# A graph layer's edge stage: each 256-edge chunk fetched once into a ring of 25, read by register

### What is the reference?

```python
msg = jax.nn.relu(x[src] + edge_attr @ W_e + b_e)          # 40000 x 512, edge_attr is 40000 x 64
aggr = jax.ops.segment_sum(msg, dst, num_segments=1250)    # dst is sorted
h = (1.0 + eps) * x + aggr
h = silu(bn(h @ V1 + c1, g1, beta1))                       # 512 -> 1024
out = layernorm(x + silu(bn(h @ V2 + c2, g2, beta2)))      # 1024 -> 512
```

### Which lines change?

The edge stage now has two sequences. Chunks: 157 are gathered, loaded, transposed and projected, each once, into a ring of RC = 25 chunks. Steps: 176 as before; in step g ScalarE reads from a table the ring place of the step's chunk, rectifies from there into a separate ring of MSG = 4 messages, and TensorE sums from those. The source indices are made anew in chunk order (a load, four transposes, a copy). The edge features are loaded from the input itself and the padded copy is gone. The accumulators move to another place in SBUF, are filled in four transfers after the last tile, and ScalarE waits for these before its first rectification. The second weight matrix is loaded after the stage.

```diff
-RING = 24
+RC = 25
+MSG = 4
+TE = (E + P - 1) // P
...
-            def copy_edges(t):
-                part = slice(t * E // NT, (t + 1) * E // NT)
-                sp.dma_start(ea_pad[part, :].rearrange("(a b) c -> a (b c)", a=32),
-                             ea[part, :].rearrange("(a b) c -> a (b c)", a=32)).then_inc(S["ea_pad_in"], 16)
...
+            def edge_features(c):
+                if c >= 4:
+                    sp.wait_ge(S["ea_p"], c - 3)
+                if c < NC - 1:
+                    sp.dma_start(ea_g[:, c % 4, :].rearrange("p (k c) -> p k c", k=2),
+                                 ea[c * CE:(c + 1) * CE, :].rearrange("(k p) c -> p k c", p=P)).then_inc(ea_in[c % 4], 16)
+                else:
+                    sp.dma_start(ea_g[0:E - c * CE, c % 4, 0:ED], ea[c * CE:E, :]).then_inc(ea_in[c % 4], 16)
...
-            sp.wait_ge(S["scl_ready"], 1)
-            by_window(0, NT - 2)
             store_table(NT - 2, NT)
-            for t in range(NT - 2, NT):
-                sp.wait_ge(S["scl_ready"], t - NT + 4)
-                by_window(t, t + 1)
...
+            sp.wait_ge(S["scl_ready"], 3)
+            by_window(0, NT)
+            for c in range(4, NC):
+                edge_features(c)
...
+            sp.wait_ge(S["hh_p"], 2 * (NW // 4))
+            for b in range(F2 // P):
+                sp.dma_start(V2_sb[:, b, :], V2[b * P:(b + 1) * P, :]).then_inc(S["v2_in"], 16)
...
-            for t in range(T):
-                if t >= RING:
-                    pool.wait_ge(S["ag2_done"], t - RING + 1)
+            pool.wait_ge(S["src2_ready"], 1)
+            for t in range(TE):
+                if t % 2 == 0 and t // 2 >= RC:
+                    pool.wait_ge(S["m2_ready"], 2 * (t // 2 - RC + NW))
                 if t >= LEAD:
                     pool.wait_ge(S["t_ready"], t - LEAD + 1)
                     pool.sem_inc(S["gate"], 1)
                 g.indirect_dma_start(
-                    out=rows2[:, t % RING, :], out_offset=None, in_=x2_tab[:, :],
+                    out=rows2[:, t // 2 % RC, t % 2, :], out_offset=None, in_=x2_tab[:, :],
                     in_offset=bass.IndirectOffsetOnAxis(ap=src_idx[:, t:t + 1], axis=0),
-                ).then_inc(gath[t % RING], 16)
+                ).then_inc(gath[t % RING_A], 16)
...
-            def rectify_rows(t):
-                act.wait_ge(S["t_ready"], t + 1)
-                a.activation(rows2[:, t % RING, :], rows2[:, t % RING, :], ACT.Relu).then_inc(S["m2_ready"], 1)
-
-            for G in range(NG):
-                rectify_rows(2 * G)
-                if G + 2 < NG:
-                    edge_T(G + 2)
-                rectify_rows(2 * G + 1)
+
+            def rectify_rows(g, k, w):
+                act.wait_ge(S["t_ready"], min(2 * g + k + 1, TE))
+                need(act, S["ag2_done"], 2 * (g - MSG) + k + 1)
+                a.activation(msg[:, g % MSG, k, :].unsqueeze(1), rows2[:, bass.ds(w, 1), k, :], ACT.Relu).then_inc(S["m2_ready"], 1)
+
+            act.wait_ge(S["acc2_in"], 4 * 16)
+            act.wait_ge(S["tab_ready"], 3)
+            for g in range(NG):
+                w = act.value_load(place_i[0:1, g:g + 1], min_val=0, max_val=RC - 1)
+                rectify_rows(g, 0, w)
+                if g + 2 < NC:
+                    edge_T(g + 2)
+                rectify_rows(g, 1, w)
...
-            for G in range(NG):
-                project_rows(2 * G)
-                project_rows(2 * G + 1)
+            for G in range(NG):
+                for t in range(2 * G, min(2 * G + 2, TE)):
+                    project_rows(t)
                 if G + 2 < NG:
                     window_onehot(G + 2)
...
+            def sum_messages(g):
+                pe.wait_ge(S["o3_ready"], g + 1)
+                need(pe, S["acc2_done"], g - 2)
+                for k in range(2):
+                    pe.wait_ge(S["m2_ready"], 2 * g + k + 1)
+                    for b in range(2):
+                        m = tm.matmul(ps[b * WD:(b + 1) * WD, SUM_BANK[g % 3], 0:SB], onehot2[:, g % 4, k, :],
+                                      msg[:, g % MSG, k, b * SB:(b + 1) * SB], start=(k == 0), stop=(k == 1))
+                    m.then_inc(S["ag2_done"], 1)
```

More of the change, by code:

```diff
@@ L45 @@
 NPAD = EP - E
-PADP = max(d for d in range(1, P + 1) if NPAD % d == 0)
 PAD_DST = 4000
@@ L80, in gnn_kernel @@
         src_pad, dst_pad = dram("src_pad", [EP], I32), dram("dst_pad", [EP], I32)
-        ea_pad = dram("ea_pad", [EP, ED])
         pen_tab, rel_tab = dram("pen_tab", [NG, CE]), dram("rel_tab", [NG, CE])
@@ L100, in gnn_kernel @@
         drel = put(base, "drel", [P, T])
-        win_i, slot_i, off_i = (put(base, n, [1, NG], I32) for n in ("win_i", "slot_i", "off_i"))
+        win_i, slot_i, place_i = (put(base, n, [1, NG], I32) for n in ("win_i", "slot_i", "place_i"))
         PAR = (("ln1_g", ln1_g, FC), ("ln1_b", ln1_b, FC), ("att", att.rearrange("h c -> (h c)"), FC),
@@ L184, in gnn_kernel @@
         peq = put(rp, "peq", [HG, 2, CE])
-        padz = put(rp, "padz", [PADP, NPAD * ED // PADP])
         pads_i = put(rp, "pads_i", [4, NPAD // 4], I32)
@@ L223, in gnn_kernel @@
         hid = view(z_hid, "hid", [P, F1 // P, D])
-        rd = [z_xr]
-        acc2 = put(rd, "acc2", [P, NW, SB])
+        rd = [z_xr + FC * F1 * 4 + 1024]
         ea_g = put(rd, "ea_g", [P, 4, 2 * ED])
@@ L229, in gnn_kernel @@
         We2 = put(rd, "We2", [P, D])
[L230 to L233, removed]
+        onehot2 = put(rd, "onehot2", [P, 4, 2, WD])
+        assert rd[0] <= z_zr
+        rows2 = view(z_hT, "rows2", [P, RC, 2, D])
+        assert z_hT + RC * 2 * D * 4 <= z_xr + FC * F1 * 4
+        msg = view(z_zr + NT * D * 4, "msg", [P, MSG, 2, D])
+        assert MSG * 2 <= NT
+        src_rows_i = view(z_gat + (F1 // P + 4) * D * 4, "src_rows_i", [P, 2, CE], I32)
+        src_rows = view(z_gat + (F1 // P + 4) * D * 4 + 8 * CE, "src_rows", [P, 2, CE])
         V1_sb = view(z_hid, "V1_sb", [P, FC, F2])
         V2_sb = view(z_hid + FC * F2 * 4, "V2_sb", [P, F2 // P, D])
+        acc2 = view(z_hid + FC * F2 * 4, "acc2", [P, NW, SB])
+        assert z_hid + FC * F2 * 4 + NW * SB * 4 <= 229344
         uT = view(z_gat, "uT", [P, F2 // P, NP])
@@ L245, in gnn_kernel @@
         ps = ctx.enter_context(nc.psum_tensor("ps", [P, 8, D], F32))
-        names = """w_in1 par_in par2_in bc_in pad_in ea_pad_in cst cstv
+        names = """w_in1 par_in par2_in bc_in pad_in cst cstv
         ends_in ends_ready spread_p cols_ready row_p  tab_ready gcol_in lists_in lists_f lists_ready
@@ L254, in gnn_kernel @@
         w1_in w2_in x_zero z2_ready z2T h2T_ready f1_mm hid_ready f2_mm u_ready
-        x2_ready we_in v2_in ea_p ea_ready tw_done t_ready m2_ready o3_ready ag2_done acc2_done v_in
+        x2_ready src_rows_in src_rows_f src_cols src2_ready we_in v2_in ea_p ea_ready tw_done t_ready m2_ready o3_ready ag2_done acc2_done v_in
         scl_ready acc2_in hh_p hh_a hh_v u_mm u_cp bn_scaled silu_done y_mm y_cp yb_p yb_last v_ready norm_ready fin_act fin_ready
@@ L259, in gnn_kernel @@
         gath = [sem(f"gath{i}") for i in range(RING_A)]
-        assert RING == RING_A
         pen_in = [sem(f"pen_in{i}") for i in range(2)]
@@ L343, in _ @@
                 move_right(t)
-                copy_edges(t)
                 if t == NT - 3:
@@ L367, in _ @@
                                  pen_tab[NB * j + i, :].partition_broadcast(H)).then_inc(pen_in[i % 2], 16)
-            copy_edges(NT - 1)
             sp.wait_ge(S["sc_done"], 2 * NB)
@@ L384, in _ @@
                 sp.dma_start(W2_sb[:, f, :], W2[f * P:(f + 1) * P, :]).then_inc(S["w2_in"], 16)
+            for b in range(2):
+                n = min(P, NC - b * P)
+                sp.dma_start(src_rows_i[0:n, b, :], src_pad[b * P * CE:(b * P + n) * CE].rearrange("(c e) -> c e", e=CE)
+                             ).then_inc(S["src_rows_in"], 16)
             def store_table(t0, t1):
@@ L412, in _ @@
                 edge_features(G)
-            sp.wait_ge(S["scl_ready"], 1)
-            by_window(0, NT - 2)
             store_table(NT - 2, NT)
-            for t in range(NT - 2, NT):
-                sp.wait_ge(S["scl_ready"], t - NT + 4)
-                by_window(t, t + 1)
[L419 to L427, removed]
+            sp.wait_ge(S["scl_ready"], 3)
+            by_window(0, NT)
+            for c in range(4, NC):
+                edge_features(c)
+                if c % 8 == 0 and c // 8 <= FC:
+                    b = c // 8 - 1
+                    sp.dma_start(V1_sb[:, b, :], V1[b * P:(b + 1) * P, :]).then_inc(S["v_in"], 16)
+            sp.wait_ge(S["hh_p"], 2 * (NW // 4))
+            for b in range(F2 // P):
+                sp.dma_start(V2_sb[:, b, :], V2[b * P:(b + 1) * P, :]).then_inc(S["v2_in"], 16)
             for t in range(NT):
@@ L444, in _ @@
             g.memset(padz_i[:], 0).then_inc(S["cst"], 1)
-            g.memset(padz[:], 0.0).then_inc(S["cst"], 1)
```

(55 more changed lines are left out.)

### What did one profiled run look like?

The page is one execution under the profiler, slowest core; times in us unless marked ns, Lnnn a source line. Parts: engine busy times, 40 slices in busy tenths (PEclk is TensorE's granted clock), DMA queues, the critical chain, the costliest instruction groups (busy, mean ns, idle before and its releaser), DMA issues.

```text
span 1602.2 us, 29550 instructions
## 1 busy us (share of the span) xinstructions
PE 1486.2 (93%) x9056; PEld 829.8 (52%) x9056; DVE 992.9 (62%) x1868; ACT 769.3 (48%) x1671; POOL 806.9 (50%) x779
## 2 busy tenths in 40 slices
PE   6959999999999999889999997999999999989995
PEld 3437767777777777534444472333333333335553
DVE  7526889889889988843000042777777777773215
ACT  3316767777767777333002010555555555553312
POOL 2227888777777777230000002777777777760000
PEclk9978999999999999889999998999999999999998
DMA  6877777777778778601000015888888888870001
GB/s 226 257 205 224 219 217 229 221 216 228 224 218 227 220 233 237 251 1 66 1 0 0 0 59 127 254 258 251 250 250 250 237 237 238 238 201 1 0 0 64
DMA packets 153210, 273.74 MB, mean 171 GB/s; under 512 B 66250, under 2 KB 93282, under 8 KB 152352
## 3 DMA queue, kind: packets, MB, share of 16 engines
q0 software_dynamic: 56784, 188.63, 39.8%
q1 hardware_dynamic: 95776, 82.49, 17.7%
q10 hardware_dynamic: 496, 0.74, 0.1%
HBM read 255.55 MB, written 18.92 MB: 171 GB/s over the span
## 4 chain that ended last, share of the span: by engine, by line
PE 68%; DMA 18%; DVE 6%; issue 3%; POOL 2%; ACT 2%; SPq 1%; ACTq 0%; DVEq 0%; POOLq 0%
DMA rows<-x_tab,src_idx 9%; PE ps L1582 8%; DMA gat<-xl_tab,src_idx 8%; PE ps L1598 8%; PE ps L1489 7%; PE ps L1614 6%; PE ps L1623 6%; PE ps L1437 6%; PE ps L1445 5%; PE ps L1460 5%; PE ps L1681 4%; PE ps L1661 4%; PE ps L1424 3%; DVE rows L1233 2%; PE ps L1605 1%
## 5 line engine op out<-in xcount | busy, mean ns | idle before, releaser
L521 POOL DMA_INDIRECT gat<-xl_tab,src_idx x352 | 416.8, 1184 | 175.9 <-DMA xl_tab<-xl_sb 55.3
L558 POOL DMA_INDIRECT rows<-x_tab,src_idx x352 | 333.3, 947 | 113.5 <-issue 57.8
L752 ACT ACTIVATE rows<-rows 128x512 f32<-128x512 f32 x352 | 221.9, 630 | 208.1 <-DVE rows L1233 205.9
L1233 DVE TENSOR_TENSOR rows<-rows,ps 128x512 f32<-128x512 f32 x352 | 237.4, 685 | 114.7 <-DMA rows<-x_tab,src_idx 70.4
L639 ACT ACTIVATE zr<-ps 128x512 f32<-128x512 f32 x352 | 199.9, 596 | 106.1 <-PE ps L1445 105.4
L1088 DVE TENSOR_TENSOR gat<-gat 128x1024 f32<-128x1024 f32 x176 | 204.0, 1220 | 56.5 <-ACT gat L657 56.5
L1623 PE MATMUL ps<-rows,onehot 128*64 128x256 f32 x1408 | 203.6, 399 | 27.8 <-ACT rows L752 26.4
L1437 PE MATMUL ps<-ident_r,gat_r 128*128 128x128 f32 x1408 | 182.2, 250 | 44.1 <-DMA gat<-xl_tab,src_idx 43.9
L1614 PE MATMUL ps<-We,eaT 64*128 64x512 f32 x704 | 200.6, 647 | 0.0
L1437 PEld LDWEIGHTS ps<-ident_r,gat_r 128*128 128x128 f32 x1408 | 154.8, 146 | 71.9 <-issue 32.6
L1623 PEld LDWEIGHTS ps<-rows,onehot 128*64 128x64 f32 x1408 | 79.6, 136 | 206.4 <-DVE onehot L1209 90.2
(11 more groups left out here) (279 smaller groups left out, 1748.4 us busy)
## 6 DMA issues: line engine op xcount, KB each, us to landing
rel_all<-rel_tab SPq DMA_DIRECT2D x176, 128.0 KB
ea_g<-ea_pad SPq DMA_DIRECT2D x176, 64.0 KB
ea_pad<-in_edge_attr_dram SPq DMA_DIRECT2D x10, 1000.0 KB, 6.7
gat<-xl_tab,src_idx POOLq DMA_INDIRECT x352, 4.1
rows<-x_tab,src_idx POOLq DMA_INDIRECT x352, 3.9
W_sb<-in_L_gnn_W_dram SPq DMA_DIRECT2D x4, 1024.0 KB, 14.1
W_sb<-in_L_gnn_W_dram SPq DMA_DIRECT2D x16, 256.0 KB, 5.2
pen<-pen_tab SPq DMA_DIRECT2D x176, 8.0 KB
```

Of the source, the lines that this page charges most:

```text
L521: g.indirect_dma_start(out=gat[:, ring_of(i, u), :], out_offset=None, in_=xl_tab[:, :], in_offset=bass.IndirectOffsetOnAxis(ap=src_idx[:, ...
L558: g.indirect_dma_start(out=rows2[:, t % RING, :], out_offset=None, in_=x2_tab[:, :], in_offset=bass.IndirectOffsetOnAxis(ap=src_idx[:, t:t ...
L752: a.activation(rows2[:, t % RING, :], rows2[:, t % RING, :], ACT.Relu).then_inc(S["m2_ready"], 1)
L1233: v.tensor_tensor(rows2[:, t % RING, :], rows2[:, t % RING, :], ps[:, pr_bank[t % 4], :], ALU.add).then_inc(S["t_ready"], 1)
```

### What were the times without the change?

| | |
|---|---|
| time, median of 3 | 1602.46 us (1596.72 to 1605.62) |
| profiled execution: its time, its span | 1604.02 us, 1602.2 us |
| TensorE busy | 1486.2 us (93%) |
| VectorE, ScalarE, GpSimd busy | 992.9, 769.3, 806.9 us |
| first and last gather of the edge stage | start at 992.3 and 1434.0 us |
| last add to a window's accumulator starts | 1440.58 us |
| granted TensorE clock, 1100 to 1440 us | 1.00 of full speed |

### What did the forecast say?

GpSimd's gathers were taken to bound the edge stage, 2.5 us a chunk. The sum was 1602.5 - 49 + 28 - 7 + 5 = 1579.5 us; predicted 1579 us, range 1564 to 1592.

### Faster or slower?

Run time went down by 1.1%.

The changed kernel takes 1585.42 us (median of 4, 1582.22 to 1587.07) against 1602.37 us (median of 4): ratio 0.9887, 95% interval 0.9851 to 0.9923. The ratio is not the quotient of the two medians, which is 0.9894. That is 17 us faster, in the direction and within the range forecast, and 6 us above the forecast value.

The account below looks back on a forecast made before the run.

Parts of the forecast that it names:

- The main cause: Edge stage: 157 chunks gathered and projected while 176 steps stay; 49 us saved, 28 us come back, net -21 us.
- The 49 us for 39 gathers: Edge stage, GpSimd's pace-setting queue: 39 fewer gathers at 1.25 us each take off 49 us.
- The 28 us for the leftover steps: Edge stage after the last chunk: 19 steps at about 1.45 us, set by ScalarE or TensorE, give back 28 us.
- The strongest way to the other side: Edge stage: register load and address hold up ScalarE, 2.8 us a step, 47 us back, about 1626 us; chance slower 0.07.
- The 5 us at the start: Edge stage start: ScalarE waits for the accumulators' move, 8.3 us, which competes with the first gathers; +5 us.
- The 7 us of the first stage: Ahead of the attention stage: the padded edge-feature copy, sharing queues with loads and stores, disappears; -7 us.

### Why was the prediction right, and where its terms were off?

**The main cause, right in kind.** The forecast was that the kernel gets faster because 19 chunks are fetched and projected once instead of twice, and that part of it comes back in the steps left over. In the trace the stretch from the 13th to the last gather shrank by 44.6 us, and the stretch after the last gather grew by 20.3 us: 24.3 us net. With 8.7 us won before the stage and 15.4 us lost at its start, that makes the measured gain of 17 us (1602.37 to 1585.42 us). A full step took about 2.51 us (two gathers of 1.256 us), a step without fetch and projection 1.04 us. Leaving the 19 leftover steps out of the changed kernel gave 1567.0 us, 18.4 us less, and its trace ends the stage 6.8 us after the last gather starts in place of 26.9 us, which shows that they are paid in full.

**The 49 us for 39 gathers, right in sum and too narrow in its reason.** The prediction credited the gathers alone, as GpSimd's queue sets the pace, and did not price TensorE's step; the 2.1 us that it gave VectorE is more than the adds in its row (two of 0.685 us), and comes out only with a one-hot (0.28 us) and a window add (0.42 us). With only the last 39 gathers taken from the kernel before, and the projections kept, the time fell by 5 us (1605.38 to 1600.07 us, ratio 0.9972, interval 0.9947 to 0.9997): TensorE works back to back at 2.34 us a step there. GpSimd with 2.51 us and TensorE with 2.34 us were nearly level, and the saving came because the change takes the work of a repeated chunk off both.

The 44.6 us are 4 us short of the 49. That is not a slower gather: the median interval between gathers is 1.251 us before and after, and the mean rose from 1.256 to 1.271 us by a few long intervals, most of them before 1090 us. Nor need it be the change: the same 300 intervals took 377.1 us in the kernel before, 378.7 us in the one without its last gathers, where the code of these intervals is the same, and 378.6 to 381.3 us in the changed kernel and its variants.

**The 28 us for the leftover steps, a term set too high.** It was worked out as two rectifications of 0.63 us each plus the register load, 1.45 us a step. It took 1.04 us. The changed kernel's groups of instructions, 1401 to 1422 us:

```profile
L751 ACT ACTIVATE msg<-rows 128x512 f32 x40 | 20.9, 614 | 0.7 <-DVE rows L1246 0.7
L1643 PE MATMUL ps<-msg,onehot 128*64 128x256 f32 x158 | 20.6, 392 | 0.7 <-DVE onehot L1221 0.7
L1232 DVE TENSOR_TENSOR acc<-acc,ps 128x256 f32 x21 | 8.8, 421 | 8.3 <-PE ps L1643 7.6 <-DVE acc L1232 0.4 <-issue 0.3
```

40 rectifications with a mean of 0.614 us fill only 20.9 us, and their starts in the trace lie 0.52 us apart: back to back they overlap by 0.09 us, and the register load hides behind them. ScalarE and TensorE are both full, so the steps run at the pace of either; which of the two would be the slower alone was not run. The Trainium skill, ScalarE: Activation LUTs, in the section What ACT_TABLE_LOAD costs, says "Back-to-back ACTIVATEs overlap by ≈ 93 ns", and the trace agrees with 0.614 - 0.520 = 0.094 us.

**The strongest way to the other side did not happen.** It was that loading and using the ring place by register holds ScalarE up in every step, 2.8 us in place of 2.5. The gathers kept their median interval of 1.251 us, 2.5 us a step. With the transfers gone the changed kernel ran at 1569.7 us with all 176 register loads in it, and the leftover steps, where ScalarE is full, show no gap for them.

**The 5 us at the start, the step that failed.** The prediction said that ScalarE's first rectification waits for the accumulators' transfers, took 8.3 us for them from the trace before, the median of four of 512 KB, and put +5 us without working out how the wait reaches GpSimd. The start lost 15.4 us in the trace. Two things were missed. First, the last transfer landed 18.8 us after its issue: four of 640 KB now run together with the first gathers. Both the size and the gathers seem to count, as four of the old 512 KB beside the gathers took up to 15.5 us, against 9.3 us at most before any gather. Second, and larger, the fixed order of TensorE's queue: the sum of step 0 stands before the projection of chunk 2, so with ScalarE held, only four tiles are projected, and as gather t waits for the add of tile t - 6, GpSimd stops after ten gathers for 10.5 us. About 2 us of the restart are TensorE's clock, 0.50 of full speed after the idle time (a projection of 2.08 us in place of 1.13 us); that is an estimate from the lengths. The kernel before had the low clock at its start too, but with the gathers going on. Three runs show the chain. Without the transfers, by a plain copy in their place, the kernel took 1569.7 us (ratio 0.9801), with the start as fast as before the change (15.3 us to the 13th gather, 15.8 us before). With no transfer but ScalarE held nearly as long by dummy copies it took 1588.5 us (0.9889), the whole loss again by the timing. With transfers of 512 KB, for which neither ScalarE nor VectorE waits, it took 1579.9 us (0.9843), but its trace begins the stage 6.8 us later than the run without transfers does, in code that is the same, so the timing overstates what the transfers cost. The wait is the main part, 13.7 of 15.9 us in the traces; the traffic alone costs 5.2 us there, and it is the traffic that gives the wait its length.

That the traffic costs anything at all fits the Trainium skill, DMA: Bandwidth & Descriptors, section Issuing engines are not separate DMA queues, by which transfers of all issuing engines interleave on the same 16 DMA engines. The traces agree: the first gathers whose landing they show took 3.6 to 4.6 us without SyncE's transfers, 9.9 and 10.5 us beside those of 512 KB, and 7.8 to 8.3 us in the changed kernel.

**The 7 us of the first stage, about right in size, shown in part.** The padded copy was said to delay the loads and stores ahead of the attention stage. The edge stage began 8.7 us earlier, 7.0 us of it already at the first gather of the attention stage, where the store of the node table fell from 8.54 to 2.48 us in the chain. With the copies put back that gather came 4.6 us later and the edge stage began 3.0 us later, and the kernel took 1587.4 us (ratio 0.9907, interval 0.9868 to 0.9946), which the timing can't tell from the changed kernel's 0.9887. What made up the rest of the 7.0 us stays open; a second trace of the same first stage as in the kernel before has that gather 1.9 us earlier, so the spread between executions is about as large.

The terms together: -49 + 28 + 5 - 7 = -23 us forecast; -44.6 + 20.3 + 15.4 - 8.7 + 0.4 = -17.2 us found. The term at the start was 10 us too small, and the leftover steps 8 us too large, so the forecast came closer than its parts by the luck of opposite signs.

### What carries over to other kernels?

When work that is repeated is split off from the steps that use it, price both kinds of step: the saving is the difference between a full and a bare step (2.51 and 1.04 us here), and the bare ones pile up after the last fetch. Before taking a fetch as the bound, look at the engine just behind it: at 2.34 us against 2.51 us it let 5 us of the fetch's 49 us through here.

A wait put at the head of a pipeline can cost more than a lead in buffers suggests, here 13.7 us of 15.9 us in spite of a lead of six gathers. Follow each engine's fixed order from the waiting instruction until it reaches the one that feeds the stage; here ScalarE's wait reached GpSimd through one sum on TensorE.

### What did the runs show of the hardware that was not expected?

Rectifications of 128x512 that take 0.63 us each when they stand alone start every 0.52 us back to back, so a busy time added from single durations was a fifth too long (0.63 against 0.52 us).

Four transfers of 512 KB landed after 9.3 us at most before the first gathers (8.3 us by median) and after up to 15.5 us beside them; four of 640 KB took up to 18.8 us beside them. The gathers' own landing rose from about 4 us to about 8 us in the changed kernel and about 10 us with the 512 KB transfers; both sides lose.
